# A transformer tower: turns, output projections and routing at the end of a half group, a shorter inverse square root

**Profiler page.** The page is one execution under the profiler, slowest core; times in us unless marked ns, Lnnn a source line. Parts: engine busy times, 40 slices in busy tenths (PEclk is TensorE's granted clock), DMA queues, the critical chain, the costliest instruction groups (busy, mean ns, idle before and its releaser), DMA issues.

```text
span 2380.8 us, 35685 instructions
## 1 busy us (share of the span) xinstructions
PE 1929.0 (81%) x12440; PEld 1771.6 (74%) x12440; DVE 1134.8 (48%) x3201; ACT 797.9 (34%) x1907; POOL 731.6 (31%) x1831
## 2 busy tenths in 40 slices
PE   7992988886838997888878889967888888889980
PEld 7991977766827786778878778866787877879880
DVE  2441434443336445564455643434665555643336
ACT  1220232223313333443433334423343333324430
POOL 3471422231056552224422320043433622330011
PEclk8896555557956657898987789987898988789995
DMA  3077000003410000001000046640001000025641
GB/s 111 18 235 231 14 4 11 12 23 114 158 32 18 1 27 11 1 5 47 14 1 12 12 127 203 200 154 13 4 1 39 26 1 9 13 86 186 198 134 32
DMA packets 77414, 151.03 MB, mean 63 GB/s; under 512 B 6345, under 2 KB 56627, under 8 KB 77142
## 3 DMA queue, kind: packets, MB, share of 16 engines
q1 hardware_dynamic: 70902, 136.49, 18.0%
q0 software_dynamic: 6336, 12.26, 1.8%
HBM read 108.67 MB, written 41.05 MB: 63 GB/s over the span
## 4 chain that ended last, share of the span: by engine, by line
PE 55%; DVE 15%; issue 14%; DMA 6%; POOL 4%; ACT 4%; SPq 3%; DVEq 0%; POOLq 0%; ACTq 0%
PE ps_proj L1010 9%; PE ps_o L1065 8%; PE ps_pt L984 6%; PE ps_proj L1085 5%; PE ps_score L1156 5%; DMA w_in<-w_all_dram 5%; PE ps_score L1043 4%; PE ps_proj L1023 4%; PE ps_proj L1139 4%; PE ps_proj L937 2%; SPq L813 2%; DVE prob L1425 2%; DVE negmax L1424 2%; ACT probt L1250 1%; ACT w_hi L1271 1%
## 5 line engine op out<-in xcount | busy, mean ns | idle before, releaser
L1320 POOL TENSOR_SCALAR tmp<-rs,var 111x1 f32<-111x1 f32 x462 | 181.7, 393 | 857.2 <-DVE rs L1396 825.7
L1156 PE MATMUL ps_score<-w,hid 128*112 128x192 f32 (+2 forms) x1680 | 315.2, 341 | 10.3 <-DVE x L1699 4.6
L1156 PEld LDWEIGHTS ps_score<-w,hid 128*112 128x112 f32 (+2 forms) x1680 | 285.5, 184 | 13.7 <-issue 6.7
L1250 ACT ACTIVATE probt<-ps_pt 111x333 f32<-111x333 f32 x308 | 138.3, 449 | 417.9 <-PE ps_pt L984 413.8
L984 PE MATMUL ps_pt<-const,prob 111*111 111x111 f32 x924 | 207.3, 346 | 86.0 <-ACT probt L1250 81.8
L984 PEld LDWEIGHTS ps_pt<-const,prob 111*111 111x111 f32 x924 | 152.5, 230 | 130.4 <-issue 63.6
L1065 PEld LDWEIGHTS ps_o<-v,probt 111*111 111x111 f32 x1584 | 237.4, 236 | 1.4 <-issue 0.5
L1065 PE MATMUL ps_o<-v,probt 111*111 111x65 f32 (+1 forms) x1584 | 229.7, 301 | 0.0
L1261 ACT ACTIVATE hid<-ps_proj 128x224 f32<-128x224 f32 (+2 forms) x360 | 133.9, 382 | 272.6 <-PE ps_proj L1139 262.8
L1308 POOL DMA_INDIRECT tin<-rows_out,idx x66 | 67.5, 1023 | 497.9 <-issue 382.9
L1043 PE MATMUL ps_score<-qk 64*111 64x111 f32 (+1 forms) x1584 | 139.8, 320 | 38.8 <-DVE logit L1616 22.3
(11 more groups left out here) (214 smaller groups left out, 4367.1 us busy)
## 6 DMA issues: line engine op xcount, KB each, us to landing
w_in<-w_all_dram SPq DMA_DIRECT2D x66, 768.0 KB, 4.4
w<-w_all_dram SPq DMA_DIRECT2D x50, 576.0 KB, 5.1
rows_in<-w_lo SPq DMA_DIRECT2D x1, 12320.0 KB, 62.0
rows_out<-w_lo SPq DMA_DIRECT2D x1, 9240.0 KB, 85.0
tin<-rows_in SPq DMA_DIRECT2D x36, 224.0 KB
rows_out<-tout SPq DMA_DIRECT2D x36, 168.0 KB
patch<-patches_dram SPq DMA_DIRECT2D x11, 333.0 KB, 3.0
wo<-wo_all_dram SPq DMA_DIRECT2D x6, 576.0 KB, 3.9
```

The lines of the kernel that those rows point to most:

```text
L1156: last = pe.matmul(bank[0:n, 0:C], hid[:, i % 2, m, at:at + n], w2[:, slot, m, :], start=(m == 0), stop=(m == FC - 1))
L1250: act.activation(probt[:, n % 4, :, :], ps_pt[0:TG, 0:3 * TG].rearrange("p (c n) -> p c n", c=3), ACT.Copy).then_inc(pt_taken, 1)
L1320: link(pool.tensor_scalar(t, r, r, v, ALU.mult, ALU.mult))
```

**Old kernel.**

| what | us |
|---|---|
| median of three runs | 2379.68 |
| lowest, highest | 2367.67, 2398.29 |
| profiled execution, its own time | 2382.7 |
| profiled execution, span | 2380.8 |
| TensorE busy (matmuls) | 1929.0 (81%) |
| VectorE busy | 1134.8 (48%) |
| ScalarE busy | 797.9 (34%) |
| GpSimd busy | 731.6 (31%) |
| mean granted TensorE clock | 0.786 |

**Reference program.**

```python
h = tok(x)
h = layernorm(h + neigh_attention(h))
x = h + causal_attention(layernorm(h))            # output projection, then a norm
h = layernorm(h + x + moe_capacity(layernorm(x))) # top 2 of 8 experts, each with a capacity
h = layernorm(h + diag_attention(h))
for i in range(4):                                # T5 layers
    h = h + attention(rms(h), bias) @ attn_o[i]
    y = relu(rms(h) @ wi[i]) @ wo[i]
    if i in (1, 3):
        y = y + moe(rms(h))                       # top 2 of 8 experts, no capacity
    h = h + y
...
# layernorm: (x - mean(x)) / sqrt(var(x) + eps);  rms: x / sqrt(mean(x * x) + eps)
# routing: logits = x @ gate; top 2; position of a token = running count of its expert
```

**Change tried.** Turns (A), output projections (Y), logits (L) and counts (CNT) stand at the slots 2 and 5, the ends of the half groups, by tables; L of the first seven groups and CNT of the first six take banks of the projection ring in place of score banks. Turns and QK of the next block move, combinations (COMB) of the stage before come first in their slots. The inverse square root takes another seed, one step with other constants and one of third order: six GpSimd operations in place of nine, and nine VectorE operations in place of twelve in the last stage.

```diff
-RSQRT_SEED = 1597463007.0
+RSQRT_SEED = 1595932665.0
+RSQRT_K1, RSQRT_K2 = 0.703952253, 2.38924456
-COMB_AT = {0: ((3, 0), (4, 2)), 1: ((5, 1), (6, 5)), 2: ((7, 3),), 3: ((8, 1),), 4: ((9, 1),), 5: ((10, 1),)}
+COMB_AT = {0: ((3, 0), (4, 1)), 1: ((5, 1), (6, 4)), 2: ((7, 4),), 3: ((8, 1),), 4: ((9, 1),), 5: ((10, 1),)}
+TURN_AT = {(4, 5): 0, (5, 2): 1, (5, 5): 2, (7, 5): 3, (8, 2): 4, (8, 5): 5, (9, 2): 6, (10, 2): 7}
+TURN_AT_LATE = {(3, 2): 0, (5, 2): 1, (5, 5): 2, (6, 2): 3, (8, 2): 4, (8, 5): 5, (9, 2): 6, (10, 2): 7}
+LOGIT_AT = {(5, 2): 0, (5, 5): 1, (6, 2): 2, (8, 2): 3, (8, 5): 4, (9, 2): 5, (10, 2): 6}
+COUNT_AT = {(5, 5): 0, (6, 2): 1, (6, 5): 2, (8, 5): 3, (9, 2): 4, (9, 5): 5}
+LOGITS_AHEAD, COUNTS_AHEAD = len(LOGIT_AT), len(COUNT_AT)
 def att_fill(a, g, last_stage, follower):
+    late = last_stage in COMBINED
...
         if b + 1 < NB:
             g0, n = BLOCKS[b + 1]
-            if i == 0:
-                slots[3].append(("A", g0))
-            if i == 1:
-                for k, x in zip((0, 3), range(g0 + 1, g0 + n)):
-                    slots[k].append(("A", x))
-            if i:
-                sixth = s.qk // 6
-                for k, slot in enumerate((4, 5) if i == 1 else (1, 2, 4, 5)):
...
+            places = [(0, 5), (1, 2), (1, 5)] if late else [(0, 2), (0, 5), (1, 2)]
+            for k, (at, slot) in enumerate(places[:n]):
+                if at == i:
+                    slots[slot].append(("A", g0 + k))
+            where = [(2, k) for k in range(6)] if late else [(1, 3), (1, 4), (2, 0), (2, 1), (2, 3), (2, 4)]
...
-    if 2 <= g:
-        slots[2].append(("Y", g - 2))
+    for k in (2, 5):
+        turn_at = TURN_AT_LATE if late else TURN_AT
+        if follower[0] == "ffn" and (g, k) in turn_at:
+            slots[k].append(("next", ("A", turn_at[(g, k)])))
+        if k == 2 and 2 <= g:
+            slots[k].append(("Y", g - 2))
+        if follower[0] == "ffn" and follower[1] in SPARSE:
+            if (g, k) in LOGIT_AT:
+                slots[k].append(("next", ("L", LOGIT_AT[(g, k)])))
+            if (g, k) in COUNT_AT:
+                slots[k].append(("next", ("CNT", COUNT_AT[(g, k)])))
     if a == DIAG and g >= 3:
-        slots[4].append(("N2", g - 3))
-    if ffn_next and 3 <= g < G:
-        slots[3].append(("next", ("A", g - 3)))
-        if follower[1] in SPARSE and g >= 4:
-            slots[2].append(("next", ("L", g - 4)))
-            if g >= 5:
-                slots[5].append(("next", ("CNT", g - 5)))
-    if not ffn_next and g == G - 1:
-        for x in range(3):
-            slots[1 + x].append(("next", ("A", x)))
+        slots[5].append(("N2", g - 3))
+    if follower[0] == "att":
+        slots[2] += {G - 2: [("next", ("A", 0))], G - 1: [("next", ("A", 2))]}.get(g, [])
+        slots[5] += {G - 2: [("next", ("A", 1))]}.get(g, [])
...
         if step[0] in ("TOK", "Q", "K", "QK", "V", "OT", "Y", "U"):
             proj[key] = len(proj)
+        elif step[0] == "L" and step[1] < LOGITS_AHEAD or step[0] == "CNT" and step[1] < COUNTS_AHEAD:
+            proj[key] = len(proj)
...
-                    bank = score_bank(key)
+                    bank, full = (proj_bank(key), proj_full) if key in PROJ else (score_bank(key), score_full)
...
-                for _ in range(3):
-                    link(pool.tensor_scalar(t, r, r, v, ALU.mult, ALU.mult))
-                    link(pool.tensor_scalar(t, t, -3.0, r, ALU.add, ALU.mult))
-                    link(pool.tensor_scalar(r, t, -0.5, None, ALU.mult))
+                z, t, u = [tmp[:, k:k + 1] for k in range(3)]
+                link(pool.tensor_scalar(z, r, r, v, ALU.mult, ALU.mult))
+                link(pool.tensor_scalar(t, z, -RSQRT_K2, r, ALU.add, ALU.mult))
+                link(pool.tensor_scalar(z, t, t, v, ALU.mult, ALU.mult))
+                link(pool.tensor_scalar(u, z, 0.375 * RSQRT_K1 ** 4, -1.25 * RSQRT_K1 ** 2, ALU.mult, ALU.add))
+                link(pool.tensor_scalar(u, u, z, 1.875, ALU.mult, ALU.add))
+                link(pool.tensor_scalar(r, u, t, -RSQRT_K1, ALU.mult, ALU.mult))
...
-                    bank, taken, value = take_score(key)
+                    bank, taken, value = take_proj(key) if key in PROJ else take_score(key)
```

More of the change, by code:

```diff
@@ L222, in neigh_order @@
     return out
-COMB_AT = {0: ((3, 0), (4, 2)), 1: ((5, 1), (6, 5)), 2: ((7, 3),), 3: ((8, 1),), 4: ((9, 1),), 5: ((10, 1),)}
+COMB_AT = {0: ((3, 0), (4, 1)), 1: ((5, 1), (6, 4)), 2: ((7, 4),), 3: ((8, 1),), 4: ((9, 1),), 5: ((10, 1),)}
[4 more added lines that the diff above has]
+LOGITS_AHEAD, COUNTS_AHEAD = len(LOGIT_AT), len(COUNT_AT)
 def att_fill(a, g, last_stage, follower):
     s = ATTS[a]
-    ffn_next = follower[0] == "ffn"
+    late = last_stage in COMBINED
     slots = [[] for _ in range(6)]
@@ L234, in att_fill @@
         slots[0].append(("OT", g - 2, s.vparts - 1))
+    if late:
+        for c, k in COMB_AT.get(g, ()):
+            slots[k].append(("prev", ("COMB", c)))
+            if c + GAT_RING < G:
+                slots[k].append(("prev", ("GAT", c + GAT_RING)))
     if g < G:
@@ L239, in att_fill @@
             g0, n = BLOCKS[b + 1]
-            if i == 0:
-                slots[3].append(("A", g0))
-            if i == 1:
-                for k, x in zip((0, 3), range(g0 + 1, g0 + n)):
-                    slots[k].append(("A", x))
-            if i:
-                sixth = s.qk // 6
-                for k, slot in enumerate((4, 5) if i == 1 else (1, 2, 4, 5)):
-                    first = (k if i == 1 else k + 2) * sixth
-                    slots[slot] += [("QK", b + 1, j) for j in range(first, first + sixth)]
+            places = [(0, 5), (1, 2), (1, 5)] if late else [(0, 2), (0, 5), (1, 2)]
[3 more added lines that the diff above has]
+            where = [(2, k) for k in range(6)] if late else [(1, 3), (1, 4), (2, 0), (2, 1), (2, 3), (2, 4)]
+            sixth = s.qk // 6
+            for k, (at, slot) in enumerate(where):
+                if at == i:
+                    slots[slot] += [("QK", b + 1, j) for j in range(k * sixth, (k + 1) * sixth)]
     if g + 1 < G:
@@ L252, in att_fill @@
             slots[(1, 4)[j]].append(("V", g + 1, j))
-    if 2 <= g:
-        slots[2].append(("Y", g - 2))
[L255 to L259, removed]
-    if a == DIAG and g >= 3:
-        slots[4].append(("N2", g - 3))
-    if ffn_next and 3 <= g < G:
-        slots[3].append(("next", ("A", g - 3)))
-        if follower[1] in SPARSE and g >= 4:
-            slots[2].append(("next", ("L", g - 4)))
-            if g >= 5:
-                slots[5].append(("next", ("CNT", g - 5)))
-    if not ffn_next and g == G - 1:
-        for x in range(3):
-            slots[1 + x].append(("next", ("A", x)))
-    if not ffn_next and g == G:
-        slots[3] += [("next", x) for x in first_block(follower[1])]
+    for k in (2, 5):
[9 more added lines that the diff above has]
+                slots[k].append(("next", ("CNT", COUNT_AT[(g, k)])))
+    if a == DIAG and g >= 3:
+        slots[5].append(("N2", g - 3))
+    if follower[0] == "att":
+        slots[2] += {G - 2: [("next", ("A", 0))], G - 1: [("next", ("A", 2))]}.get(g, [])
+        slots[5] += {G - 2: [("next", ("A", 1))]}.get(g, [])
+        if g == G:
+            slots[3] += [("next", x) for x in first_block(follower[1])]
     r = LOAD0[follower]
@@ L583, in tower @@
         last_nr = sb("last_nr", [TG, 4, G])
-        tmp = sb("tmp", [TG, 2])
+        tmp = sb("tmp", [TG, 3])
         logit = sb("logit", [TG, G, E])
@@ L1103, in ffn_step @@
                                          stop=(i == len(terms) - 1))
-                    last.then_inc(score_full, 1)
+                    last.then_inc(full, 1)
                 elif kind == "CNT":
-                    bank = score_bank(key)
+                    bank, full = (proj_bank(key), proj_full) if key in PROJ else (score_bank(key), score_full)
                     at = SCATTERS.index((f, step[1]))
@@ L1111, in ffn_step @@
                     pe.matmul(bank[0:TG, E:2 * E], ones_m, both[:, at % 2, :], start=True,
-                              stop=True).then_inc(score_full, 1)
+                              stop=True).then_inc(full, 1)
                 elif kind == "X":
@@ L1315, in norm @@
                 m = n % NORM_RING
-                v, r, t = var[:, m:m + 1], rs[:, m:m + 1], tmp[:, 0:1]
+                v, r = var[:, m:m + 1], rs[:, m:m + 1]
                 pool.wait_ge(stats_ready, n + 1)
-                for _ in range(3):
-                    link(pool.tensor_scalar(t, r, r, v, ALU.mult, ALU.mult))
-                    link(pool.tensor_scalar(t, t, -3.0, r, ALU.add, ALU.mult))
-                    link(pool.tensor_scalar(r, t, -0.5, None, ALU.mult))
+                z, t, u = [tmp[:, k:k + 1] for k in range(3)]
[5 more added lines that the diff above has]
+                link(pool.tensor_scalar(r, u, t, -RSQRT_K1, ALU.mult, ALU.mult))
                 mean, xg, xng = mv[:, m, 0:1], x[:, g, :], xn[0:TG, g, 0:C]
```

(9 more changed lines are left out.)

**Predicted.** TensorE was taken to set the pace in the attention stages, stopping at a few fixed places. Routing 28, root 17, turns' wait 3 and clock 12 summed to 60 us: from 2380 to 2320 us, range 2260 to 2380.

**Outcome.** Faster: a run takes 9.6% less time than it did.

| what | before | after |
|---|---|---|
| median | 2383.2 us (four runs) | 2152.44 us (four runs, 2142.18 to 2172.53) |
| ratio, 95% interval | 1 | 0.9042 [0.895, 0.9135] |
| profiled execution, its own time | 2382.7 us | 2172.53 us |
| span of it | 2380.8 us | 2170.6 us |
| mean granted clock | 0.786 | 0.817 |

What follows compares the result with a forecast made beforehand.

Steps and rivals of the forecast that it cites:

- The side: Whole kernel: faster by over 2% at chance 0.57, within 2% 0.36, slower by over 2% 0.07.
- A turn's wait for the turn before it: Turns waiting for the previous split, 57.8 us, mostly at the ends of stages where nothing is spread; 3 us counted.
- The clock: Attention stages, chiefly causal: without recurring TensorE stops some stretches should hold the high clock level; 12 us counted.
- Routing in the projection ring: Attentions: scores no longer wait for routing logits in score banks; 28 us counted of 38.
- the quarter that was allowed: Share of the 38 us of routing waits that may return as waits of the projections behind the logits.
- the 38 us counted: Waits for routing over the kernel: 22.3 us in one logit row plus 16 in smaller rows (logit, upto, both).
- The shorter root: Inverse square root on GpSimd, three of nine operations fewer: each normalisation ends about 1.1 us sooner; 17 us counted.
- The way to a slower kernel: VectorE lump, some 5 us, before the softmax shift delays T5 probability transposes, clock falls: some 2430 us; slower chance 0.07.

**Why the prediction was wrong.**

The side was right and the size wrong: 60 us were forecast, 231 measured (ratio 0.9042 [0.895, 0.9135]). The main cause is the new places of the turns and of the work around them in the attentions: with the old places put back into the changed kernel it took 2316.8 us, 164 over the 2152.4, and the new places alone took 126 us off the kernel before.

1. A turn's wait for the turn before it: forecast 3 us. This is the step that failed. All turns share one bank, and the next has to wait until ScalarE and VectorE have copied the last one out (its split). The row stood in the profile as the largest of the three that were weighed, 57.8 us, and was written off as lying at the ends of stages. But 53.8 of it lay within the attentions, as the same view cut to one stage would have shown: 13.1 us in the first T5 attention alone, three stops of 4.4 us, each where two turns stand in one slot and the first one's split queues behind two softmax shifts on VectorE. After the change it is 0.4 us. Putting three pairs of turns, back to back, into each of five attentions of the changed kernel cost 58 us; with the old places, moving one turn out of each of these pairs won 57.

2. The clock: forecast 12 us. In the six attentions behind the first one TensorE's idle time fell by 106 us and the busy time of the same matmuls by 106 us too. The forecast named the mechanism, but set it at a quarter of the idle time. Around one stop of 4.38 us in the second T5 attention the granted clock goes 1.00, 0.79, 0.50, 0.99: behind the stop 8 us ran at 1.2 in place of 2.4 GHz. The Trainium skill (TensorE: Matmul & The Clock Gate, What's actually happening) puts it so: "the default state is throttled, and activity releases the throttle"; the trace agrees around this stop. The Trainium skill (TensorE: Matmul & The Clock Gate, A second HAM failure mode) tells of a clock that swings when TensorE idles briefly and often between groups of matmuls; causal attention fits only in part, as it stood mostly at the low level, at a mean of 0.53 before with TensorE busy 89% of the time, and of 0.66 after at 95%. What holds its clock down stays open, for idle time alone does not order it: with the old places put back it had 14.7 us of idle time at 0.52, with routing back in the score banks 21.7 us at 0.62.

3. Routing in the projection ring: forecast 28 us. The mechanism held: scores wait for no logit after the change, and the transposition ahead of the output projection waits 3.6 us for logits and 2.9 for counts in their place, less than the quarter that was allowed. (5 of the 38 us counted were counts that waited for their own operand and not for a bank.) Putting the score banks back cost 60 us, in the three attentions that route and in no other; the first T5 attention, which does not, stayed at 166 us. In these three TensorE's idle time grew by 31 us, near the forecast, and its busy time by 35: the missing half is the clock of point 2.

4. The shorter root: forecast 17 us; the old root put back cost 24 us, with intervals that touch (0.9132 to 0.9206 against 0.895 to 0.9135). The forecast of 1.1 us less for each root held: the median root took 3.32 us before and 2.24 after.

5. The way to a slower kernel was a lump of turn, projection, logit and count on VectorE that holds up the next softmax shift. The lump did come: in the second T5 attention after the change VectorE is at turn, projection and logit from 1132.23 to 1136.47 us, 4.2 us, before the next shift. The waits of the probability transposes for ScalarE in the four T5 attentions did grow, from 27.3 to 34.5 us, but the clock there did not fall: it stood at 0.81 to 0.84 before and at 0.90 to 0.93 after. The second and fourth T5 attentions, which route and have this lump, went from 221 to 182 us.

The three parts undone one at a time give 164 + 60 + 24 = 248 us for 231, so they overlap little. What stays open is how the 164 us divide beyond the pairs of turns (57): the profile points to QK projections that stand right behind the turn they need, and new places of QK alone were not tried.

**What to carry to other kernels.**

Cut a wait that is summed over the whole kernel into stages before writing it off, and ask of each stop what stood ahead of its releaser on that engine: here a split of 0.7 us cost 4.4, because it queued behind 3.2 us of other work. Where one bank is shared, spread its users, and give the engine that frees it a place in the order where it has just finished its long work. Where TensorE's clock falls in stops, price the clock stage by stage and leave a wide range: over the six attentions it gave back as much as the idle time, but 40 us for 16 of idle time in causal attention and 1 us for 14 in DIAG.

**What the runs showed of the hardware.**

In the first attention, of which the change touches only the root, TensorE ran at the low level while the profile shows no idle time of it. The kernel after, and then the changed kernel with routing back in the score banks, which has the same instructions in this stage (busy time by engine, granted clock, DMA):

```profile
120.00:160.00 40.00, 40.00 (x179) 37.22 (x178) 9.41 (x28) 6.45 (x16) 10.32 (x27) 0.50 0.35 116
```

```profile
120.00:160.00 40.00, 40.00 (x320) 37.17 (x318) 22.37 (x66) 13.66 (x32) 21.24 (x53) 0.96 0.73 234
```

Both are wholly busy by the profile, which models the ends of matmuls, at a mean of 0.50 and of 0.96 of full speed. The Trainium skill (TensorE: Matmul & The Clock Gate, What's actually happening) would have activity release the clock; in the first of these stretches it did not, and the measurement decides. Why one execution fell into it is open. It cost 18.6 us: the stage ended at 310.5 us at the low clock and at 291.9 us at the high one. That is little for such a clock, since the faster one then stood 48.2 us in one wait of the probability transposes. A single profile can thus carry a difference of this size that no edit made.
